# Linear attention and a spectral layer on one core: inverse denominators repeated over q's rows by copies in SBUF

## What was changed

In inner groups up to group 27 the repetition is no longer made by TensorE. Each block's 32 rows of `z_f` are copied four times, by DMA from SBUF to SBUF, into one of two row buffers (the tiles that held the two halves). For this the columns of Wq and Wk are put in another order on the host, so that a block of 128 partitions holds its heads in a pattern that repeats every 32 rows. Boundary groups and the groups of the tail keep the matmuls. The lists of the four engines are put in a partly different order in inner steps.

```diff
+def by_pe(s):
+    return boundary(s) or TPG * s > TAIL
+def pe_groups(s):
+    return sum(by_pe(g) for g in range(s + 1))
+def copied_groups(s):
+    return s + 1 - pe_groups(s)
+def head_of(p):
+    return p // REP % 4
...
+        z_rows = [z_hi[:].bitcast(F32), z_all[:].bitcast(F32)]
...
+            def spread_z(n):                      # SyncE
+                s, u = divmod(n, C)
+                if group_ok(s) and not by_pe(s):
+                    sp.wait_ge(z_ok, s + 1)
+                    wait(sp, qp_ok, 4 * s if u < 2 else n - 1)
+                    for j in range(C):
+                        sp.dma_start(z_rows[u % 2][j * HR:(j + 1) * HR, :], z_f[u * HR:(u + 1) * HR, :]).then_inc(zs_in[u % 2], 16)
...
                 load_xa(m + 4)                    # SyncE, inner step
                 load_xa(m + 5)
+                spread_z(n)
+                spread_z(n + 1)
+                spread_z(n + 2)
+                spread_z(n + 3)
                 load_xa(m + 6)
...
                 scale_u(n - 2)                    # GpSimd, inner step
+                scales_x(n - 2)
+                q_low(n)
                 scales_1(m + 6)
-                q_low(n)
-                scales_x(n - 2)
+                q_low(n + 1)
                 scales_1(m + 7)
-                q_low(n + 1)
...
-                z_high(s)                         # ScalarE, inner step
...
+                square_y(n - 4)
                 make_x1f(m + 4)
-                square_y(n - 4)
...
-                make_x1f(m + 6)
                 q_high(n + 1)
...
                 exp_k(m)
+                make_x1f(m + 6)
...
             def z_high(s):
-                if not group_ok(s):
+                if not (group_ok(s) and by_pe(s)):
...
             def q_scaled(n):
                 if tile_ok(n):
                     s, u = divmod(n, C)
-                    dve.wait_ge(zb_done, n + 1)
-                    dve.tensor_tensor(q_T[:, s % 5, u, :], z_bank(u, s)[:], q_T[:, s % 5, u, :], ALU.mult).then_inc(qp_ok, 1)
+                    if by_pe(s):
+                        dve.wait_ge(zb_done, 4 * pe_groups(s) - 3 + u)
+                        z = z_bank(u, s)[:]
+                    else:
+                        dve.wait_ge(zs_in[u % 2], 128 * copied_groups(s) - 64 + 64 * (u // 2))
+                        z = z_rows[u % 2]
+                    dve.tensor_tensor(q_T[:, s % 5, u, :], z, q_T[:, s % 5, u, :], ALU.mult).then_inc(qp_ok, 1)
...
                 q_feature(m)                      # VectorE, inner step
-                z_low(s)
...
                 centre_h(n - 2)
+                stats_1(m + 5)
+                affine_h(n - 2)
+                moments_1(m + 5)
+                q_feature(m + 1)
                 q_scaled(n)
-                affine_h(n - 2)
-                stats_1(m + 5)
-                q_feature(m + 1)
                 stats_u(n - 2)
                 q_scaled(n + 1)
-                moments_1(m + 5)
                 moments_u(n - 2)
                 finish(n - 4)
+                normalise_u(n - 2)
+                add_x(n - 2)
+                stats_x(n - 2)
+                q_feature(m + 2)
                 q_scaled(n + 2)
-                normalise_u(n - 2)
+                moments_x(n - 2)
+                q_scaled(n + 3)
                 stats_1(m + 6)
-                q_feature(m + 2)
-                add_x(n - 2)
+                q_feature(m + 3)
                 moments_1(m + 6)
-                q_scaled(n + 3)
-                stats_x(n - 2)
-                q_feature(m + 3)
-                moments_x(n - 2)
+                residual(n - 1)
                 stats_1(m + 7)
+                x3t_low(n - 3)
+                stats_h(n - 1)
                 moments_1(m + 7)
-                residual(n - 1)
-                stats_h(n - 1)
-                x3t_low(n - 3)
...
-                if inner(s):                      # TensorE
-                    turns_free(0, n - 3)
-                    spread_z(0, s)
...
-                if inner(s):
-                    spread_z(1, s)
...
-                if inner(s):
-                    spread_z(2, s)
...
-                if group_ok(s):
-                    spread_z(3 if inner(s) else 1, s)
+                if boundary(s):
+                    spread_z(1, s)
...
+        if n != "wv":
+            w_t = w_t.reshape(512, 4, 4, 4, 8).transpose(0, 1, 3, 2, 4).reshape(512, 512)
+            a[bias] = a[bias].reshape(4, 4, 4, 8).transpose(0, 2, 1, 3).reshape(512)
```

More of the change, by code:

```diff
@@ L188, in build @@
         xe_in = sems("xe_in", 2)
+        zs_in = sems("zs_in", 2)
         xa_in, xb_in, out_st, wd_in = sems("xa_in", 2), sems("xb_in", 3), sems("out_st", 3), sems("wd_in", 2)
@@ L675, in z_high @@
             def z_high(s):
-                if not group_ok(s):
+                if not (group_ok(s) and by_pe(s)):
                     return
                 act.wait_ge(z_ok, s + 1)
+                wait(act, qp_ok, 4 * s)
                 copy(z_hi[:], z_f[:]).then_inc(zhi_ok, 1)
@@ L1107, in mask_kv, with wait_spread @@
                 dve.tensor_tensor(kv_T, kv_bank[:].rearrange("p (c n) -> p c n", c=C), mask4, ALU.mult).then_inc(kv_ok, 1)
+            def wait_spread(s):
+                if by_pe(s):
+                    dve.wait_ge(zlo_ok, pe_groups(s))
+                else:
+                    for i in range(2):
+                        dve.wait_ge(zs_in[i], 128 * copied_groups(s))
             def invert(s):
@@ L1115, in invert @@
                 else:
-                    dve.wait_ge(zlo_ok, s)
+                    wait_spread(s - 1)
                 dve.reciprocal(z_f[:], den_bank(s)[:]).then_inc(z_ok, 1)
             def z_low(s):
-                if not group_ok(s):
+                if not (group_ok(s) and by_pe(s)):
                     return
-                dve.wait_ge(zhi_ok, s + 1)
-                wait(dve, zb_done, 4 * s)
+                dve.wait_ge(zhi_ok, pe_groups(s))
+                wait(dve, zb_done, 4 * pe_groups(s) - 4)
                 dve.scalar_tensor_tensor(out=z_all[:], in0=z_hi[:], scalar=low_row, in1=z_f[:], op0=ALU.mult,
@@ L1996, in spread_z @@
                 if u == 0:
-                    pe.wait_ge(zlo_ok, s + 1)
+                    pe.wait_ge(zlo_ok, pe_groups(s))
                 if TPG * s > TAIL:
@@ L2157, in step @@
                 project_q(3, t)
-                if group_ok(s):
-                    spread_z(3 if inner(s) else 1, s)
+                if boundary(s):
+                    spread_z(1, s)
                 attention(n - 1)
                 if tile_ok(n - 3):
-                    if group_ok(s):
-                        pe.wait_ge(qp_ok, 4 * s + (4 if inner(s) else 2))
+                    if boundary(s):
+                        pe.wait_ge(qp_ok, 4 * s + 2)
                     turns_free(m + 4, n - 3)
@@ L2259, in constants @@
     back = (back / d).astype(np.float32)
-    own = np.tile((np.arange(P) // 32)[:, None] == np.arange(HR)[None, :] // REP, (1, 4))
+    own = np.tile(head_of(np.arange(P))[:, None] == np.arange(HR)[None, :] // REP, (1, 4))
     head = np.arange(P) // 32
@@ L2263, in constants @@
     sel[P - 1] = 1.0
-    consts = np.concatenate([np.eye(P), head[:, None] == head[None, :], own, sel, -(np.arange(P) % 2)[:, None]], axis=1).astype(np.float32)
-    heads = (np.arange(P) // REP)[:, None] == (np.arange(d) // 32)[None, :]
+    consts = np.concatenate([np.eye(P), head[:, None] == head_of(np.arange(P))[None, :], own, sel, -(np.arange(P) % 2)[:, None]], axis=1).astype(np.float32)
+    heads = (np.arange(P) // REP)[:, None] == (np.arange(d) // P * 4 + head_of(np.arange(d) % P))[None, :]
     heads = heads & (np.arange(P) % REP < 2)[:, None]
```

## What the kernel has to compute

```python
q = jax.nn.elu(q) + 1.0
k = jax.nn.elu(k) + 1.0
kv = jnp.einsum('nshd,nshm->nhmd', k, v)
z = 1.0 / jnp.einsum('nlhd,nhd->nlh', q, k.sum(axis=1) + EPS_ATTN)
ctx = jnp.einsum('nlhd,nhmd,nlh->nlhm', q, kv, z).reshape(b, s, h)
hs = ctx @ Wd.T + bd + x
out = (hs - mu) / jnp.sqrt(var + EPS_LN) * gamma + beta
x = x + _layernorm(out)
x = x + _layernorm(_L0_ffn_ref(_layernorm(x)))
```

## The kernel as it stood

| | |
|---|---|
| Median of 3 runs | 2151.67 us |
| Profiled execution: its time, its span | 2154.61 us, 2152.7 us |
| TensorE busy | 2067.6 us (96%) |
| VectorE, ScalarE, GpSimd busy | 1603.8, 994.0, 990.9 us |
| Spread products (L2003) | 128 matmuls, 55.3 us of records, mean 434 ns |
| `z_low` (L1125), `q_scaled` (L1132) | 32 x 745 ns, 128 x 676 ns |
| Inversion (L1117) | 32 x 3350 ns |
| Moved by DMA | 120.03 MB, 56 GB/s |
| Granted clock of TensorE, mean | 0.992 |

### Profiler output for the unedited kernel

One profiled execution on the slowest core, in us unless ns is written; L12 is line 12 of the kernel. 1 busy time (PEld: TensorE's weight loads), 2 busy tenths in 40 slices (PEclk: granted clock), 3 DMA queues, 4 the chain that ended last, 5 costly groups with the idle time before them and its releaser, 6 DMA issues.

```text
span 2152.7 us, 28846 instructions
## 1 busy us (share of the span) xinstructions
PE 2067.6 (96%) x9568; PEld 1643.1 (76%) x9568; DVE 1603.8 (75%) x2761; ACT 994.0 (46%) x1775; POOL 990.9 (46%) x1827
## 2 busy tenths in 40 slices
PE   6999999999999999999999999999999999998786
PEld 4877777877778777877787777787777878786565
DVE  5544777778777877777778787778777787777885
ACT  4444444544445444444554444454444454443233
POOL 2122445535444454444545344454544445443576
PEclk9999999999999999999999999999999999999899
DMA  5201111121111111121111211112111111111111
GB/s 181 68 20 54 35 55 44 56 64 55 59 45 55 59 50 59 50 65 54 40 59 50 69 58 41 59 40 69 59 50 57 48 55 59 50 40 45 39 59 59
DMA packets 65601, 120.03 MB, mean 56 GB/s; under 512 B 6960, under 2 KB 8624, under 8 KB 65456
## 3 DMA queue, kind: packets, MB, share of 16 engines
q1 hardware_dynamic: 65456, 118.21, 17.3%
HBM read 84.62 MB, written 33.55 MB: 55 GB/s over the span
## 4 chain that ended last, share of the span: by engine, by line
PE 51%; DVE 24%; POOL 15%; issue 6%; ACT 3%; DMA 1%; ACTq 0%; DVEq 0%; POOLq 0%
PE bank L1913 15%; PE bank L1915 14%; PE bank L1914 14%; POOL q_hl L400 3%; DVE late L1212 2%; DVE late L1187 2%; DVE bn L1056 2%; DVE k_f L1085 2%; DVE x_T L1071 2%; DVE late L1234 2%; POOL r L335 1%; DVE bnu L1200 1%; PE bank L2037 1%; PE bank L1985 1%; PE bank L1925 1%
## 5 line engine op out<-in xcount | busy, mean ns | idle before, releaser
L393 POOL TENSOR_TENSOR x_hl<-x1f,x_hl 128x512 fp32r<-128x512 f32 x128 | 166.2, 1298 | 224.9 <-ACT x_hl L619 224.9
L400 POOL TENSOR_TENSOR q_hl<-q_T,q_hl 128x512 fp32r<-128x512 f32 x128 | 166.7, 1303 | 164.4 <-ACT q_hl L619 163.5
L1913 PE MATMUL bank<-w_m,x_T 128*128 128x512 f32 x512 | 208.8, 408 | 16.4 <-DVE x_T L1228 16.3
L1913 PE MATMUL bank<-kvw,q_hl 128*128 128x512 f32 x512 | 209.4, 409 | 7.9 <-POOL q_hl L400 4.5
L1913 PE MATMUL bank<-x_T,w_qT 128*128 128x512 f32 x512 | 210.5, 411 | 1.4 <-DVE x_T L1071 1.4
L1913 PE MATMUL bank<-w_kT,x_T 128*128 128x512 f32 x512 | 208.1, 407 | 3.1 <-DVE q_T L1079 3.1
L1913 PE MATMUL bank<-k_hl,x_hl 128*128 128x512 f32 x512 | 205.9, 402 | 1.5 <-DVE k_hl L1091 1.5
L1915 PE MATMUL bank<-w_m,x_T 128*128 128x512 f32 x512 | 204.5, 399 | 0.0
L1914 PE MATMUL bank<-w_m,x_T 128*128 128x512 f32 x512 | 204.1, 399 | 0.0
L1915 PE MATMUL bank<-kvw,q_hl 128*128 128x512 f32 x512 | 203.6, 398 | 0.0
L1914 PE MATMUL bank<-kvw,q_hl 128*128 128x512 f32 x512 | 203.6, 398 | 0.0
(11 more groups left out here) (158 smaller groups left out, 4999.5 us busy)
## 6 DMA issues: line engine op xcount, KB each, us to landing
xa<-x_dram SPq DMA_DIRECT2D x132, 256.0 KB, 2.7
late<-x_dram SPq DMA_DIRECT2D x122, 256.0 KB, 2.7
out_dram<-late SPq DMA_DIRECT2D x114, 256.0 KB, 2.1
w_d<-wd_dram SPq DMA_DIRECT2D x32, 256.0 KB, 2.9
out_dram<-x1f SPq DMA_DIRECT2D x14, 256.0 KB, 2.0
q_T<-wq_dram SPq DMA_DIRECT2D x2, 512.0 KB, 8.2
kx_T<-wk_dram SPq DMA_DIRECT2D x2, 512.0 KB, 8.9
late<-wr_dram SPq DMA_DIRECT2D x1, 1024.0 KB, 11.2
```

The costliest lines, as they stand in the source:

```text
L393: pool.tensor_tensor(x1_hl[:, m % 2, 1, :], x1f[:, m % 5, :], x1_hl[:, m % 2, 0, :], ALU.subtract).then_inc(x1lo_ok, 1)
L400: pool.tensor_tensor(q_hl[:, n % 2, 1, :, :], q_T[:, s % 5, :, i * P:(i + 1) * P], q_hl[:, n % 2, 0, :, :], ALU.subtract).then_inc(qlo_ok, 1)
L1913: pe.matmul(dst, left_hi, right_hi, start=start, stop=False, **kw)
```

## Measured

The kernel now needs 0.76% more time.

The changed kernel takes 2169.7 us (median of 3, 2168.75 to 2169.82) against 2151.67: a ratio of 1.0076, interval 1.0053 to 1.0099. It is slower by about 18 us, where 19 us of matmuls left TensorE.

The account below looks back on a forecast made before the run. The prediction took TensorE to bound the kernel where the change acts. 84 matmuls at 0.23 us gain 19.3 us, about one is lost to small waits: 2133 us, 2126 to 2144 in 8 of 10 cases.

Parts of the forecast that it names:

- That TensorE bounds the kernel there: In an inner step inside a batch, TensorE, busy 61.37 of 62.00 us, was claimed to set the time.
- That about one microsecond would be lost to small waits: Across the changed inner steps, new small waits were to take about one us off the 19.3 us gained.
- That 0.23 us per matmul leave TensorE: In inner groups 1 to 27, 84 spread matmuls leave TensorE's stream at 0.23 us each, 19.3 us in all.
- That the copies land in time: On SyncE's queue, the second eight 64 KB copies lie by 780.4 us, before the last scaling near 780.7: tight, but holding.
- That the low half of x3's transpose is the deadline to watch, and is met: VectorE's next deadline after the scalings: the low half done near 784.7 us, so that little is lost.
- The way to the slower side: Copies land 2 us later, TensorE waits 1.6 us in each of 21 steps, 34 us against 19: 2166 us; slower 0.07.

## Review

### Why the prediction was wrong

The main cause of the slowdown is that an inner step's length was set by a chain through VectorE and GpSimd that holds none of the removed matmuls, and that the change made this chain 0.95 us longer: the scaling of q now reads both operands from SBUF and, in the new order of the lists, collides with GpSimd's subtraction for x. The last instruction of the chain's first part (`affine_h`, for which VectorE waits for an inverse root from GpSimd) ends 28.78 us after the step's inversion before and 29.73 after, and the step grew from 61.13 to 62.07 us. With the scaling reading PSUM again and all else as changed, copies included, the kernel took 2154.84 us, where the changed kernel took 2169.7 and the kernel before, measured beside it, 2152.28.

**That TensorE bounds the kernel there: failed.** The prediction took 61.37 busy of 62.00 us for proof that the stream sets the step, and so counted 84 x 0.23 = 19.3 us as time off the end. With those 84 matmuls taken out and nothing else changed the kernel took 2150.74 us, a ratio of 0.9993 (0.9983 to 1.0002). An engine that is nearly always busy can still be paced from outside, by a few short waits. In that step of the kernel before, TensorE's records leave 0.63 of 61.13 us free, and two waits for VectorE take that up, 0.40 us at 764.71 and 0.24 at 798.31 (its timeline):

```profile
764.71 0.47 PE L1913 MATMUL bank<-kvw,q_hl 128*128 128x512 f32 x1 [0.40 <-DVE late L1234]
...
798.31 0.66 PE L2037 MATMUL bank<-cst,late 128*128 128x128 f32 x4 [0.24 <-DVE x_T L1071]
```

Once the chain was made about a microsecond shorter, TensorE ran the step with all its matmuls in 60.66 us: it came close behind the chain, but did not set the step. The Trainium skill (Perfetto Trace Analysis, section Identifying the Most-Contended Engine) also says that the matmuls' busy share doesn't tell how close TensorE is to its limit, and names the busy share of the weight loads as one better measure. The trace agrees as far as it goes: in that step they are busy 48.11 of 61.13 us, 79%.

The chain could have been read before. This is the trace's chain of waits of the kernel before, in that step: start, duration, what.

```profile
764.71 0.47 PE bank L1913
767.77 0.76 DVE late L1158
...
774.39 0.59 DVE q_T L1132
775.43 0.56 POOL r L335
...
776.70 0.56 POOL rsy L335
777.28 0.75 DVE late L1234
...
782.30 1.29 POOL q_hl L400
...
786.60 1.25 POOL q_hl L400
788.09 0.56 POOL rsh L335
788.68 0.75 DVE late L1187
789.43 0.60 DVE k_f L1085
...
797.57 0.70 DVE x_T L1071
798.31 0.66 PE bank L2037 x4
```

From 767.77 to 798.31 it stays off TensorE, on VectorE and GpSimd but for 1.1 us of ScalarE, and all four spread matmuls (770.77 to 779.76) fall into that stretch.

**That about one microsecond would be lost to small waits: failed.** The 21 inner steps didn't become some 18 us shorter; they became 19.2 us longer. The prediction gave no price to a scaling that reads both operands from SBUF, nor to the new order; the scalings that read the second row buffer took 0.94 us on average instead of 0.68.

**That 0.23 us per matmul leave TensorE: right as far as the waits show it.** With the matmuls alone taken out, 19.3 us by this count, TensorE's waits between 250 and 1960 us grew by 15.3 us, from 9.8 to 25.1, in an unchanged time; in the changed kernel they are 39.3 us.

**That the copies land in time: right, by two sizes that cancel.** The scalings from the second row buffer waited for them 2.1 us in the whole run. In this step the last copy was down 19.7 us after the inversion, as forecast (780.4, or 19.75 after it). But a copy took 0.6 us to issue and not 0.47, and it landed 2.0 us after its issue began and not 2.7; that the two make up for each other is luck.

**That the low half of x3's transpose is the deadline to watch, and is met: wrong twice.** It was to be done near 24.0 us after the inversion and was done at 24.84, and TensorE waited 0.38 us for it; 0.34 us of the delay is that the `finish` ahead of it waited longer for GpSimd. More telling, the count stopped there: five instructions on, VectorE waits for the inverse root of h, which comes at the end of 7.7 us of GpSimd's work without a longer pause (782.60 to 790.29), and k's features are queued behind it. With that root moved ahead of one subtraction on GpSimd, the changed kernel took 2152.24 us.

**The way to the slower side: the size was near, the mechanism was not.** It was 34 us of stalls on late copies against the 19 gained, for 2166 us. The copies held VectorE up by 2.1 us in all, and nothing was gained to set against a loss, so that its figure lies near 2169.7 is luck.

**Order or operand?** Either one put back is nearly enough: with the three engines' lists as before and the copies kept it took 2154.85 us, with the operand in PSUM and the new lists 2154.84. So it takes both: the second SBUF operand does the harm, and the new order sets the scaling, and a centring that grew from 0.75 to 1.42 us, beside GpSimd's subtractions. In the old order the same scalings took 0.77 us on average from the second buffer, not 0.94. Of the 2 to 3 us that stay, those with the old lists are just clear of no change (ratio 1.0004 to 1.0024), those with the PSUM operand are not (0.9997 to 1.0018); their cause stays open.

**Was it the chain and not a symptom?** With GpSimd's subtraction ahead of the root cut to 4 of 128 columns and all matmuls in, the kernel took 2141.98 us against 2154.03; with the matmuls out as well, 2137.76. So the matmuls are worth 1.5 us, not clear of noise, while the chain is long and 4.2 us once it is shorter.

### What to carry to other kernels

Before instructions are taken off an engine that looks full, look for them in the chain of waits of one repeated step; if they aren't there, their time can't be gained until the chain is shorter. Leaving them out of the old kernel, with nothing put in their place, tells in one run what their removal can be worth. When an operand moves from PSUM to SBUF, check what GpSimd does at that moment, and follow in-order lists past the first deadline that is met.

### What the hardware showed

A VectorE instruction with two operands in SBUF and a GpSimd instruction that reads SBUF didn't run side by side here: the one that started second was held. In the changed kernel a scaling that began at 773.95 kept its 0.68 us, while the subtraction that began at 774.03 took 1.76 us instead of 1.29; the next scaling began beside that subtraction and took 1.18 instead of 0.67; with the root moved ahead, an `affine_h` that began 0.06 us after a subtraction took 1.77 instead of 0.75. Scalings with one operand in PSUM kept 0.67 to 0.68 us in the same place. The Trainium skill has this rule (SBUF — State Buffer, section Who interferes with whom): VectorE's second SBUF input comes through a read interface that it shares with GpSimd, the lock on it is exclusive, and the order of issue decides who is blocked. The trace agrees on the order. The time lost in the three cases, 0.47, 0.51 and 1.02 us, is somewhat less than what the instruction ahead still had to run by its record, 0.60, 0.63 and 1.22 us.

A copy of 64 KB inside SBUF took 2.0 us to land in the median, scarcely less than the 2.1 of a 256 KB store from SBUF to memory in the kernel before, and sixteen copies per group held VectorE up by 2.1 us in the whole run.
